# Two one-hot buffers in place of six in the plain slot sums of a GNN kernel

## The diff under test

`HOTS` goes from 6 to 2. The ring of one-hots has two buffers. Ahead of the loop VectorE builds one one-hot in place of five, and in the loop, ahead of its wait for the product of tile t, it builds that of tile t + 1 in place of t + 5.

```diff
 BANKS = 6
-HOTS = 6
+HOTS = 2
 HALVES = 2
```

## The program it belongs to

```python
def _rel_graph_conv(h, basis, coeff, bias, src, dst, etype, norm):
    W = jnp.einsum('rb,bdf->rdf', coeff, basis)
    Hr = jnp.einsum('nd,rdf->nrf', h, W)
    msg = Hr[src, etype] * norm
    agg = jax.ops.segment_sum(msg, dst, num_segments=N)     # 123750 edges, N = 3750, 128 features
    return agg + bias
...
h = jax.nn.relu(_rel_graph_conv(feat, basis1, coeff1, bias1, src, dst, etype, norm))
out = _rel_graph_conv(h, basis2, coeff2, bias2, src, dst, etype, norm)
...
# the GCN layer
weighted = h[src] * edge_weight[:, None]
aggregated = jax.ops.segment_sum(weighted, tgt, num_segments=num_nodes)
in_deg = jax.ops.segment_sum(edge_weight, tgt, num_segments=num_nodes)
```

## Baseline

| | |
|---|---|
| median of 3 runs | 11112.84 us (11104.81 to 11115.59) |
| profiled execution | 11110.58 us, span 11108.9 us |
| TensorE, products | 7521.9 us busy, 68% |
| VectorE | 6168.7 us busy, 56% |
| GpSimd | 6628.5 us busy, 60% |
| ScalarE | 3220.2 us busy, 29% |

### Profiler output for the unedited kernel

How to read it: one execution, slowest core, us unless ns; L and a number is a source line. 1 busy time by engine, 2 the same in 40 slices (tenths; PEclk the granted TensorE clock), 3 DMA queues, 4 the chain that set the end, 5 groups by cost and what they waited for, 6 DMA issues and landing times. The chain is left out here.

```text
span 11108.9 us, 163779 instructions
## 1 busy us (share of the span) xinstructions
PE 7521.9 (68%) x37173; PEld 5500.8 (50%) x37173; DVE 6168.7 (56%) x21451; ACT 3220.2 (29%) x10474; POOL 6628.5 (60%) x7026
## 2 busy tenths in 40 slices
PE   4444444444467777678888677677577777788888
PEld 3222223333324555434444366565566666787877
DVE  5555544444424555555554466666566666677777
ACT  1111110000012111000000244444344444677777
POOL 4666666666644666656666566666466664556664
PEclk5666665555568888655555565666666666899999
DMA  3222223111143111111111122222122221211111
GB/s 89 70 78 74 77 79 81 46 47 46 47 152 143 45 46 45 44 48 46 46 46 46 46 49 49 49 49 49 45 50 50 49 49 40 79 42 42 42 42 41
DMA packets 297939, 639.01 MB, mean 58 GB/s; under 512 B 125149, under 2 KB 165984, under 8 KB 285534
## 3 DMA queue, kind: packets, MB, share of 16 engines
q0 software_dynamic: 223872, 420.21, 15.1%
q1 hardware_dynamic: 73470, 212.61, 5.7%
HBM read 479.52 MB, written 152.84 MB: 57 GB/s over the span
## 5 line engine op out<-in xcount | busy, mean ns | idle before, releaser
L1310 POOL DMA_INDIRECT relsum_rows<-relation_table,tab_idx x1870 | 1763.7, 943 | 1124.3 <-issue 383.3
L1362 PE MATMUL relsum_sums<-relsum_hot,relsum_rows 128*128 128x128 f32 x3740 | 1036.8, 405 | 940.7 <-issue 525.7
L1362 PEld LDWEIGHTS relsum_sums<-relsum_hot,relsum_rows 128*128 128x128 f32 x3740 | 785.5, 268 | 1237.0 <-issue 1210.2
L1098 POOL DMA_INDIRECT conv_rows<-tensor_table,src_idx x997 | 940.0, 943 | 727.1 <-PE conv_sums L2480 314.3
L1098 POOL DMA_INDIRECT gat1sum_rows<-gat_table,src_idx x997 | 942.0, 945 | 580.8 <-PE gat1sum_sums L2091 260.7
L1098 POOL DMA_INDIRECT gat2sum_rows<-gat_table,src_idx x997 | 942.1, 945 | 559.6 <-PE gat2sum_sums L2091 284.9
L728 POOL DMA_INDIRECT records<-sort_recs,place_rows x968 | 926.7, 957 | 569.0 <-DVE place_rows L235 292.4
L1310 POOL DMA_INDIRECT gcnsum_rows<-x_table,src_idx x997 | 943.3, 946 | 535.6 <-issue 244.2
L2089 PE MATMUL gat1sum_sums<-gat1sum_hot,gat1sum_scaled 128*128 128x128 f32 x1994 | 679.3, 439 | 422.9 <-DVE gat1sum_scaled L2018 369.3
L2089 PE MATMUL gat2sum_sums<-gat2sum_hot,gat2sum_scaled 128*128 128x128 f32 x1994 | 671.6, 436 | 406.6 <-DVE gat2sum_scaled L2018 276.7
L1320 DVE TENSOR_SCALAR relsum_hot<-relsum_digits,dst_rel,w 128x128 f32<-128x128 f32 x1994 | 808.8, 406 | 101.4 <-issue 100.7
(11 more groups left out here) (436 smaller groups left out, 16145.8 us busy)
## 6 DMA issues: line engine op xcount, KB each, us to landing
relation_table<-table_row SPq DMA_DIRECT2D x30, 2048.0 KB
relation_table<-sort_space SPq DMA_DIRECT2D x40, 1024.0 KB
place_lo_wide<-lo_rows SPq DMA_DIRECT2D x121, 256.0 KB
relsum_rows<-relation_table,tab_idx POOLq DMA_INDIRECT x1870
relation_table<-place_extra SPq DMA_DIRECT2D x20, 1024.0 KB
gcnsum_rows<-x_table,src_idx POOLq DMA_INDIRECT x997
gat1sum_rows<-gat_table,src_idx POOLq DMA_INDIRECT x997
gat2sum_rows<-gat_table,src_idx POOLq DMA_INDIRECT x997
```

What stands on the lines that cost most here:

```text
L1098: pool.indirect_dma_start(bufs[:, t % depth, :], None, table, bass.IndirectOffsetOnAxis(ap=idx[:, t:t + 1], axis=0)).then_inc(landed[t % l ...
L1310: pool.indirect_dma_start(rows[:, t % depth, :], None, table, bass.IndirectOffsetOnAxis(ap=idx[:, t:t + 1], axis=0)).then_inc(landed[t % d ...
L1362: mm = pe.matmul(bank[:, 0:P], part, hot[:, t % HOTS, :], start=k == 0, stop=k == len(tile_rows) - 1)
```

## A guess before measuring

The prediction took GpSimd's gathers to pace the three sums, with TensorE at the same pace in the GCN sum. It added 11113 + 80 + 40, about 11233 us, and forecast 11230 us, range 11090 to 11480 us.

## On the chip

New time over old: 1.0071, so slower.

The kernel with two one-hots takes 11186.12 us, the median of 8 runs (11170.85 to 11198.6), against 11107.67 us before (8 runs, 11098.93 to 11115.59). The ratio is 1.0071, with a 95% interval of 1.0060 to 1.0082: 78 us more.

The account below looks back on a forecast made before the run.

Parts of the forecast that it names:

- GpSimd sets the pace, 1.24 us a tile: In the three plain sums, GpSimd's gathers pace the tiles, one following the other after about 1.24 us where nothing holds it.
- In the steady state the second one-hot is ready in time and costs nothing: In the plain sums, VectorE's one-hot and addition take 0.82 us of a 1.24 us tile, so no cost.
- Gaps of VectorE that now reach TensorE, 80 us in the GCN sum: GCN sum: 2.4 us of a 3.69 us gap reach TensorE; 58 gaps, 140 us, less 60 for GpSimd idling.
- the strongest way to the other side: Plain sums: VectorE's gaps only wait for TensorE and shrink; GpSimd stays the pace; 11113 us; chance within 0.2% 0.27.
- The relational sums, 40 us, as TensorE's short tiles catch up: In both relational sums, TensorE's tile is shorter and catches up, so only 40 us is added for both.
- The rival that the clock costs it: In relsum2, TensorE's products run slower, following one by one: busy 877.5 us before, 920.4 after; no chance given.

## Afterwards

### Why the time rose as forecast, and where the sum was wrong

The forecast was 11230 us for two one-hots in place of six, 117 us more when added up from 11113; measured were 78 us more, 11186.12 against 11107.67 us, a ratio of 1.0071 (1.0060 to 1.0082). The direction held, and the time lies in the stated range; the two terms of the sum, 80 us for the GCN sum and 40 us for the relational sums, were both off.

The change acts in three sums: two relational ones, relsum1 and relsum2, and the GCN sum. In each, for a tile of 128 edges, TensorE multiplies gathered rows by a one-hot, a matrix that VectorE builds, and VectorE adds the product to the result.

**The main cause.** With two one-hots VectorE has one finished ahead of TensorE, and it builds the next one only behind its addition and behind the other work that stands there. TensorE lacks a one-hot meanwhile. The most of it falls on relsum2, where VectorE weighs basis parts for 1.29 us (median) at every seventh tile. Before, TensorE had begun all short products ahead of the weighing; now two of them come behind it at each of the 124 places. That stage went from 1285.0 to 1337.4 us, 52.4 of the 79.1 us that the three stages lost together. With two one-hots in this sum alone the kernel took 43 us more (ratio 1.0035). With the weighing left out, the step from six to two in relsum2 cost 17 us of that stage in place of 52, and 24.5 us of the whole in place of 43.

Both the order and the number count. With two everywhere and the build moved ahead of the other work alone, relsum2 took 34 us less than in the old order, and the kernel 27 us more than with six (1.0025). With the build moved ahead of the addition too, relsum2 took 32 us less, and the kernel 14 us less than with six (0.9986, 0.9977 to 0.9995). With three in the old order relsum2 took 43 us less than with two, and the kernel was as with six (1.0004). In all three one product comes behind each weighing in place of two.

**GpSimd sets the pace, 1.24 us a tile.** This held only in part. Where nothing holds it, a gather follows the other after 0.94 us of work and 0.30 us idle, before and after. But the tiles of the three sums followed at 1.43, 1.29 and 1.45 us in the mean even before, and in the GCN sum GpSimd waited for products for 203 us before and 318 us after. That the loss shows as its idle time, 53.6 and 15.5 us more, follows from its fixed busy time and proves nothing.

**In the steady state the second one-hot is ready in time and costs nothing.** This held in the GCN sum, where a build and an addition are 0.82 us of a 1.24 us tile. Where nothing else stands between, TensorE's tiles follow at 1.24 us after the change too:

```profile
5500.36 0.58 PE L1360 MATMUL gcnsum_sums<-gcnsum_hot,ones 128*1 128x128 f32 x2
...
5501.60 0.58 PE L1360 MATMUL gcnsum_sums<-gcnsum_hot,ones 128*1 128x128 f32 x2
```

In relsum1 it was not ready ahead of TensorE: with two one-hots the product starts 0.05 to 0.15 us behind the end of its one-hot in 985 of 997 tiles, against one tile with six. Yet the stage lost only 8.5 us. So a product right behind its one-hot costs little by itself.

**Gaps of VectorE that now reach TensorE, 80 us in the GCN sum.** This step failed: the sum lost 18.2 us. The forecast took a 3.69 us gap ahead of an addition, during which TensorE went on, for a delay of VectorE's own, and let it fall on TensorE after the change. It counted 58 such gaps, and 68 of 3 us or more are there before the change; the count was not the fault. But VectorE was waiting for the product's signal. Counting tiles from the stage's start, the product of the tile added at 5513.74 had its recorded end at 5509.67. With two one-hots such waits shrank, from 611 us in 276 waits to 170 us in 147, and of the gaps of 3 us or more 5 are left. That the gaps are only waits for TensorE and shrink is what the forecast had named as the strongest way to the other side. Nor had TensorE gone on freely before: it stood 101.3 us in this sum for additions that free a bank. After the change that wait was gone, and its idle time ahead of the tiles was 203.0 us in place of 187.6, 15.4 us more.

**The relational sums, 40 us, as TensorE's short tiles catch up.** This step named the wrong mechanism: relsum1 lost 8.5 us and relsum2 52.4, together 61 us. It left out the work that VectorE does beside the sums. In relsum2 a tile of 0.46 us catches up with nothing while VectorE weighs for 1.3 us; two such tiles wait behind it. TensorE's idle time ahead of the three short products and the parts at these places grew from 281 to 314 us. That the total came near is luck: the GCN term was 62 us too high, the relational term 21 us too low.

**The rival that the clock costs it.** TensorE was busy for 43 us more in relsum2. But the mean granted clock of the stage was 0.80 of full speed before and 0.81 after, and with the weighing left out TensorE was busy for 52 us more while the stage took 17 us more; so its busy time isn't what set the end.

**What stays open.** 17 to 25 us of relsum2's loss are there without the weighing. The weighing's share, 0.4 to two thirds, is known only roughly, as each stage time is that of one execution. relsum1's 8.5 and the GCN sum's 18.2 us were not taken apart; in the GCN sum a build behind VectorE's other work there, flags and window starts, left TensorE idle for 1.56 us, but how much of the 18 this makes wasn't run by itself. And why the kernel with the build ahead of the addition came out below the kernel before is not explained by the three sums.

The Trainium skill, Perfetto Trace Analysis, section Optimization Strategy, says that a gap that repeats on the engine that should be saturated can mean that there is not enough SBUF or PSUM for the next tile, and names the number of buffers. Here a repeating gap, 1.26 us in the median, stood ahead of the first product behind each weighing of every seventh tile. The trace agrees in that a third buffer gave back 43 us of relsum2; but with the same two buffers and the build moved it gave back 32 us, so it was also a matter of order.

### What to carry to other kernels

Before a ring of buffers is shortened, list all that the producing engine does between two builds, and not only the build and its partner. Count how many of the consumer's shortest tiles fall behind the longest such stretch. The ring need not cover all of them: here two buffers in relsum2, with two tiles behind it, cost 43 us of the whole, while three buffers in all sums, with one behind it, took the time of six (1.0004). If memory is wanted, also try the build directly behind the wait that frees its buffer; here two buffers in that order took no longer than six as a whole (0.9986), though by the traces relsum2 kept 10 to 22 us of its loss. And a consumer that seems to run far ahead in the trace isn't proof that the other engine is late: see whether that engine waits for a signal. See too whether another ring, here the PSUM banks, already ends the lead before the shortened one does.

### What the runs showed of the hardware

TensorE's records ran ahead of its signals. Before the change the median time from the recorded end of a tile's product to the start of its addition was 4.48 us in relsum1 and 3.78 us in the GCN sum; after it, 1.18 us and 0.13 us. VectorE had been idle in many of these waits (276 in the GCN sum). GpSimd waits for the same product when it needs the row buffer back, 24 tiles on, and was released at the same moment. In the timeline of the kernel before, VectorE's addition at 5516.54 us came after 2.06 us of idle time, and GpSimd's gather for the tile 24 further on 0.14 us behind it:

```profile
5516.68 0.94 POOL L1310 DMA_INDIRECT gcnsum_rows<-x_table,src_idx  x1 [1.54 <-PE gcnsum_sums L1362]
```

Counting from the stage's start, the tile added at 5516.54 had its product's recorded end at 5510.91. The lag went with the lead that the buffers allowed: in the old order, 4.5 us with six one-hots in relsum1, 2.8 us with three, 1.2 us with two.

The Trainium skill, Perfetto Trace Analysis, section Tensor Engine Instruction (MATMUL, LD_WEIGHTS), says that the end time of a TensorE record is an estimate from the instruction's size and a delay of SBUF, and that the semaphore is updated only once PSUM has acknowledged all bytes. The trace agrees in direction, a signal behind the recorded end; why it is as much as 5.6 us behind isn't shown by any run here.
